# The sum of squares at the start of the FFN: VectorE alone adds what is left, TensorE takes six tiles

**Trace summary.** One profiled execution on the slowest core, in us unless ns is written; L12 is line 12 of the kernel. 1 busy time (PEld: TensorE's weight loads), 2 busy tenths in 40 slices (PEclk: granted clock), 3 DMA queues, 4 the chain that ended last, 5 costly groups with the idle time before them and its releaser, 6 DMA issues.

```text
span 1177.8 us, 14088 instructions; the slowest of 8 cores (1169.8 to 1177.8 us)
## 1 busy us (share of the span) xinstructions
PE 1106.5 (94%) x5080; PEld 512.4 (44%) x5080; DVE 346.4 (29%) x638; ACT 225.9 (19%) x430; POOL 193.8 (16%) x247
## 2 busy tenths in 40 slices
PE   5799849999999999999999984999999999999996
PEld 5544324444444444444443432444444444444442
DVE  4388750101101010101039875321121202020243
ACT  1175330100101010101037532101010101010144
POOL 3044441000000100000035434100100000000000
PEclk9999979999999999999999997999999999999998
DMA  8996005544444444444239800994647474655077
GB/s 134 170 167 108 1 1 88 97 84 73 72 73 72 75 71 82 75 78 73 36 50 166 145 1 0 210 202 72 145 73 153 71 153 75 141 99 118 1 285 286
DMA packets 37027, 120.10 MB, mean 102 GB/s; under 512 B 4864, under 2 KB 5984, under 8 KB 34912
## 3 DMA queue, kind: packets, MB, share of 16 engines
q0 software_dynamic: 22192, 84.82, 44.5%
q1 hardware_dynamic: 14768, 34.39, 7.8%
HBM read 170.45 MB, written 33.55 MB: 173 GB/s over the span
## 4 chain that ended last, share of the span: by engine, by line
PE 88%; DVE 5%; issue 3%; ACT 2%; POOL 2%; DVEq 0%; DMA 0%; ACTq 0%; POOLq 0%
PE ps L714 85%; PE ps L296 3%; POOL acc L943 2%; DVE acc L417 1%; DVE R L406 1%; ACT sqp L596 1%; DVE R L429 1%; DVE R L401 0%; ACT sqd L603 0%; ACT carry L589 0%; DVE bnagg L488 0%; DVE band L267 0%; DMA small_sb<-small 0%; PE ps L799 0%; DVE acc L422 0%
## 5 line engine op out<-in xcount | busy, mean ns | idle before, releaser
L714 PE MATMUL ps<-wr,R 128*128 128x512 bf16 x3136 | 700.3, 382 | 5.4 <-DVE R L406 5.4
L714 PEld LDWEIGHTS ps<-wr,R 128*128 128x128 bf16 x3136 | 308.3, 98 | 382.9 <-issue 18.8
L484 DVE BATCH_NORM_STATS2 bnbuf<-scr 128x6 f32<-128x512 bf16 x128 | 88.8, 694 | 627.0 <-ACT scr L704 626.7
L704 ACT CAST scr<-ps 128x512 bf16<-128x512 f32 x128 | 75.0, 586 | 744.7 <-PE ps L714 744.7
L714 PE MATMUL ps<-R 128*128 128x512 bf16 x960 | 215.4, 379 | 0.0
L714 PEld LDWEIGHTS ps<-R 128*128 128x128 bf16 x960 | 93.9, 98 | 113.3
L919 POOL DMA_DIRECT2D wr<-w x98 | 52.0, 539 | 537.5 <-PE ps L714 535.2
L943 POOL TENSOR_TENSOR acc<-acc,sqp 128x512 f32<-128x512 f32 x76 | 103.3, 1359 | 91.6 <-ACT sqp L596 88.6
L429 DVE TENSOR_TENSOR R<-R,mB 128x1024 bf16<-128x1024 bf16 (+1 forms) x44 | 47.3, 1080 | 23.7 <-ACT mB L619 16.1
L596 ACT ACTIVATE sqp<-R 128x512 bf16<-128x512 bf16 x80 | 49.2, 620 | 8.3 <-POOL acc L943 8.0
L714 PE MATMUL ps<-R,band0b 128*128 128x512 bf16 x128 | 48.4, 383 | 1.1 <-DVE R L406 0.9
(11 more groups left out here) (163 smaller groups left out, 367.8 us busy)
## 6 DMA issues: line engine op xcount, KB each, us to landing
wr<-w POOLq DMA_DIRECT2D x98, 512.0 KB, 5.3
R<-u POOLq DMA_DIRECT2D x16, 1024.0 KB, 31.4
o<-R SPq DMA_DIRECT2D x64, 256.0 KB, 6.0
R<-w POOLq DMA_DIRECT2D x30, 512.0 KB, 5.5
o<-R SPq DMA_DIRECT2D x20, 512.0 KB, 4.0
o<-wr SPq DMA_DIRECT2D x12, 512.0 KB, 4.3
masks<-levels SPq DMA_DIRECT2D x1, 512.0 KB, 5.2
auxb<-lora_bias POOLq DMA_DIRECT2D x15, 34.0 KB, 6.1
```

Source lines behind the costliest of these rows:

```text
L484: V.bn_stats(bnbuf[:, tb * 48 + os * 6:tb * 48 + os * 6 + 6], scr_of(tb, os)).then_inc(v_bn, 1)
L704: S.copy(scr_of(tb, os), ps[tb][:, :]).then_inc(a_ev, 1)
L714: return T.matmul(out, lhsT, rhs, start=start, stop=stop)
```

**Old kernel.**

| what | value |
|---|---|
| time, median of 3 runs | 1179.66 us (1175.01 to 1338.99) |
| the profiled execution's own time / its span | 1178.87 / 1177.8 us |
| TensorE (PE) busy | 1106.5 us, 94% |
| VectorE (DVE), ScalarE (ACT), GpSimd (POOL) busy | 346.4, 225.9, 193.8 us |
| GpSimd's adds of squares (L943) | 76, mean 1359 ns |
| VectorE's adds of squares (L417) | 44, mean 864 ns |
| granted TensorE clock, 135 to 150 us of the span | 1.00 |
| the same, 160 to 171 us / 175 to 195 us | 0.50 / 1.00 |

**Reference program.**

```python
# _L0_attn_ref: y = long convolution of u with the S4 kernel K, + D*u  (along the 4096 axis)
x = _layernorm(x + _L0_attn_ref(x, ...), axis=-1)
# _L0_ffn_ref:
base_out = einsum('bsi,oi->bso', x, W) + b
gates = softmax(einsum('bsi,ei->bse', x, Wr), axis=-1)
proj_r = einsum('bsi,eri->bser', x, A)
lora_mix = einsum('bse,bseo->bso', gates * 2.0, einsum('bser,eor->bseo', proj_r, Bm))
x = _layernorm(x + base_out + lora_mix, axis=-1)
```

**Patch.** For `h1`, 14 squares (not 12) go to GpSimd during the convolution. The other 18 go through three tiles in turn (`sqd` and the two `sqp`, once GpSimd is done with them): twelve are added by VectorE, and six are summed by TensorE with a matrix of ones into the PSUM bank where `chain_ex` then adds the join. `centre` of `h1` comes after the join, partly between the parts of the gates' chain. TensorE's first FFN products (`tb` 1 and 0) no longer wait for the last evictions, and `chain_ex`, `chain_t1` and `chain_t2` have other places among the products.

```diff
         def squares_p(h):
             odd = list(range(1, NCH, 2))
-            return odd if h % 2 == 0 else odd[:12] + [2, 6, 10, 14, 18, 22, 26, 25, 27, 30, 29, 31]
+            return odd if h % 2 == 0 else odd[:14]
         def squares_d(h):
-            return list(range(0, NCH, 2 if h % 2 == 0 else 4))
+            return list(range(0, NCH, 2)) if h % 2 == 0 else list(range(0, 24, 2))
+        def squares_e(h):
+            return [] if h % 2 == 0 else [24, 26, 28, 29, 30, 31]
+        NXS = 18
+        def n_x(h, i):
+            return NXS * (h // 2) + i
+        def x_tile(k):
+            return (sqd, sqp[0], sqp[1])[k % NXS % 3]
...
+            def add_square_x(h, i):
+                V.wait_ge(a_sx, n_x(h, i) + 1)
+                k = 12 * (h // 2) + i
+                if i == 0:
+                    V.wait_ge(pe_ex, h)
+                    V.tensor_copy(acc[1][:, :], x_tile(i)[:, :]).then_inc(v_sx, 1)
+                else:
+                    V.wait_ge(v_sx, k)
+                    V.tensor_add(acc[1][:, :], acc[1][:, :], x_tile(i)[:, :]).then_inc(v_sx, 1)
...
-                for i in range(8):
-                    add_square(h1, i)
+                for i in range(12):
+                    add_square_x(h1, i)
+                join_squares(h1)
+                for i in range(4):
                     centre(h1, 4 * i, 4)
-                join_squares(h1)
                 chain_var(h1)
+                for i in range(4, 6):
+                    centre(h1, 4 * i, 4)
                 chain_logits(h1)
+                for i in range(6, 8):
+                    centre(h1, 4 * i, 4)
                 chain_gates(h1)
...
+            def square_x(h, i):
+                it = (squares_d(h) + squares_e(h))[i]
+                S.wait_ge(v_r, 32 * h + (it ^ 1) + 1)
+                if i < 3:
+                    S.wait_ge(g_sp, n_p(h + 1))
+                    S.wait_ge(v_sd, n_d(h))
+                elif i < 15:
+                    S.wait_ge(v_sx, 12 * (h // 2) + i - 2)
+                else:
+                    S.wait_ge(pe_sx, 6 * (h // 2) + i - 14)
+                S.activation(x_tile(i)[:, :], R[:, rt(h, it)], AF.Square, scale=1.0 if i < 12 else 1.0 / 64).then_inc(a_sx, 1)
...
-                    if c >= 4:
-                        square_p(h1, 2 * c - 7)
-                square_d(h1, 0)
-                square_p(h1, 2)
+                    if c >= 2:
+                        square_p(h1, 2 * c - 3)
+                for i in range(4):
+                    square_x(h1, i)
                 chain_stat(h1)
+                for i in range(4, 6):
+                    square_x(h1, i)
                 chain_mean(h1)
-                for i in range(1, 8):
-                    square_d(h1, 4 * i)
-                    for it in {6: (26, 25, 27), 7: (30, 29, 31)}.get(i, (4 * i + 2,)):
-                        square_p(h1, it)
+                for i in range(6, NXS):
+                    square_x(h1, i)
...
-                mm(ps[7][:, :], invn[:, :], acc[1][:, :], True, True).then_inc(pe_ex, 1)
+                mm(ps[7][:, :], invn[:, :], acc[1][:, :], h % 2 == 0, True).then_inc(pe_ex, 1)
+            def chain_squares(h, first, last):
+                T.wait_ge(a_mB, h + 1)
+                for i in range(first, last):
+                    T.wait_ge(a_sx, n_x(h, i) + 1)
+                    mm(ps[7][:, :], onesb[:, :], x_tile(i)[:, :], i == 12, False).then_inc(pe_sx, 1)
...
                 T.wait_ge(a_cv, 15 * (h1 + 1))
+                first4, last4 = range(4), range(4, 8)
+                ffn(p, 0, 0, (1, 0))
+                stats(h1, 14)
                 T.wait_ge(v_r, 32 * (h1 + 1))
-                first4, last4 = range(4), range(4, 8)
-                ffn(p, 0, 0, (1, 0, 2, 3))
-                stats(h1, 14)
                 stats(h1, 15)
-                ffn(p, 0, 1, (1, 0, 2))
+                ffn(p, 0, 0, (2, 3))
+                ffn(p, 0, 1, (1, 0))
                 chain_mean(h1)
-                ffn(p, 0, 1, (3,))
-                for itg in range(2, 5):
-                    ffn(p, 0, itg, first4)
+                ffn(p, 0, 1, (2, 3))
+                ffn(p, 0, 2, first4)
+                chain_squares(h1, 12, 15)
+                ffn(p, 0, 3, first4)
+                chain_squares(h1, 15, 18)
                 chain_ex(h1)
+                ffn(p, 0, 4, first4)
+                chain_t1(h1)
                 ffn(p, 0, 5, first4)
-                chain_t1(h1)
-                for itg in range(3):
+                for itg in range(2):
                     ffn(p, 0, itg, (4, 5, 6))
                 chain_t2(h1)
-                ffn(p, 0, 3, (4, 5, 6))
+                for itg in range(2, 4):
+                    ffn(p, 0, itg, (4, 5, 6))
```

More of the change, by code:

```diff
@@ L121, in build_nc @@
             sem(n) for n in ("a_cv", "a_sp", "a_sd", "a_cs", "a_st", "a_mB", "a_s", "a_e", "a_aux", "a_ev", "a_l2", "a_tn"))
-        g_sp = sem("g_sp")
+        g_sp, a_sx, v_sx, pe_sx = sem("g_sp"), sem("a_sx"), sem("v_sx"), sem("pe_sx")
         v_cen = [sem(f"v_cen{i}") for i in range(2)]
@@ L155, in n_d @@
         def n_d(h):
-            return sum(len(squares_d(i)) for i in range(h))
+            return 16 * ((h + 1) // 2)
+        def n_x(h, i):
+            return NXS * (h // 2) + i
+        def x_tile(k):
+            return (sqd, sqp[0], sqp[1])[k % NXS % 3]
         mark = {}
@@ L417, in add_square @@
                     V.tensor_add(acc[1][:, :], acc[1][:, :], sqd[:, :]).then_inc(v_sd, 1)
+            def add_square_x(h, i):
[7 more added lines that the diff above has]
+                    V.tensor_add(acc[1][:, :], acc[1][:, :], x_tile(i)[:, :]).then_inc(v_sx, 1)
             def join_squares(h):
                 V.wait_ge(g_sp, n_p(h + 1))
-                V.wait_ge(v_sd, n_d(h + 1))
+                if h % 2:
+                    V.wait_ge(v_sx, 12 * (h // 2 + 1))
+                else:
+                    V.wait_ge(v_sd, n_d(h + 1))
                 V.tensor_add(acc[1][:, :], acc[1][:, :], acc[0][:, :]).then_inc(v_ex, 1)
@@ L427, in centre @@
                 V.wait_ge(a_sp, n_p(h) + 1 + max(k for k, i in enumerate(squares_p(h)) if i < it + n))
-                V.wait_ge(a_sd, n_d(h) + 1 + max(k for k, i in enumerate(squares_d(h)) if i < it + n))
+                if h % 2:
+                    V.wait_ge(a_sx, n_x(h, 1 + max(k for k, i in enumerate(squares_d(h) + squares_e(h)) if i < it + n)))
+                else:
+                    V.wait_ge(a_sd, n_d(h) + 1 + max(k for k, i in enumerate(squares_d(h)) if i < it + n))
                 V.tensor_sub(R[:, rt(h, it, n)], R[:, rt(h, it, n)], grid(mB, 0, (0, n), (1, TT))).then_inc(v_cen[h % 2], n // 2)
```

**Effect.** Change in run time: -3.2%.

| | before | after |
|---|---|---|
| time, median of 4 runs each | 1179.37 us | 1141.14 us (1137.85 to 1141.66) |
| the profiled execution's own time / its span | 1178.87 / 1177.8 us | 1141.66 / 1140.6 us |
| mean granted TensorE clock, slowest core | 0.977 | 0.995 |

The ratio of the times is 0.9682, with a 95% interval of 0.9648 to 0.9716: 37.5 us less, where 32 were forecast; 1141.14 us lies inside the range, near its lower end.

What follows compares the result with a forecast made beforehand. TensorE was taken to bound the kernel (1106.5 of 1177.8 us busy). About 22 us a pass saved, less 5.6 us coming in, gave net 16 a pass, 32 for both: about 1147 us, range 1139 to 1157.

Steps and rivals of the forecast that it cites:

- GpSimd's share: In the sum of squares at each FFN pass's start: GpSimd's share in the squares, not their hand-over, sets the pace.
- The wait for the squares goes: Start of each FFN pass: TensorE no longer stands 15.3 us until VectorE has joined the two sums.
- The reason: VectorE begins at 133.9, and an add takes 0.8 us, because GpSimd is idle: VectorE's late squares: adds begin after two centring steps, twelve end near 143.5, the join near 144.5 us.
- the rival that the hand-over of squares from ScalarE to VectorE sets the pace: At the squares: they still hold TensorE 15 us a pass, about 1183 us; no chance of its own given.
- The gap before the FFN's first product: TensorE's 2.68 us wait for the last eviction, and 1.8 us more in the first 16 products, lie on the path.
- The slower pace behind the wait: After the wait for the join: 18 products at 0.377 us each, the next 36 at 0.216; costs about 2.3 us more.
- What comes in: New costs a pass, together 5.6 us: stall and slower pace at TensorE's squares, six extra products, the second transposes.
- the six products: TensorE's six extra products on squares cost 6 x 0.216 = 1.3 us a pass.
- A stall of 2.7 us at TensorE's squares with 1 us of slower pace: TensorE reaches its squares near 141.7, the later two come about 144.3: 2.7 us stall, perhaps 1 us slower pace.
- The stall at the second transposes: Gates' chain, with centring steps of 1.35 us each between its parts: about 0.6 us at the second transposes.

**Why the prediction was right, and where its sizes were off.**

The change takes 37.5 us away (ratio 0.9682), and the prediction said 32, with 1139 to 1157 as its range. The main cause of the outcome is that VectorE's join of the squares is there before TensorE asks for it: at 142.8 us of the span instead of 167.1, so that TensorE's wait of 15.3 us a pass falls away. What makes the join early is mostly the new order of ScalarE's and VectorE's work: with that order alone in the kernel before (and one more operation of VectorE moved ahead, which adds the identity to a weight tile), and GpSimd still adding twelve squares, the join came at 153.3 us and the kernel took 1147.55 us against 1178.64. That the total came near does not rest on the cause that the prediction names, GpSimd's share: its sum asks when the new adds end, not why the old ones ended late.

- **The wait for the squares goes (15.3 us a pass).** Right. The longest wait of TensorE in that stretch is now 0.5 us.
- **The reason: VectorE begins at 133.9, and an add takes 0.8 us, because GpSimd is idle.** The numbers held (133.4 us, and 0.80 from one add to the next, of which the add is 0.69). With them fell the rival that the hand-over of squares from ScalarE to VectorE sets the pace: it adds 0.1 us. But this account left out why the squares were late before. ScalarE stood 12 us behind the statistics and the mean, with nothing for GpSimd to add, and the centring stood between VectorE's adds. Centring after the join, with ScalarE still late, left a wait of 7.8 us (1166.57 us); with the squares early too it was 1.4 to 1.8 us (1147.55 us). The new split with the old order left 8.2 us a pass (1158.22 us). So neither the split nor GpSimd's absence does it alone; the order does most of it. It also keeps the two engines' adds apart (with it VectorE's late adds took 0.69 us each, where four of seven took 1.64 beside GpSimd's); how much of the gain comes by that, no run separates. What the split adds is not shown by itself. In the first pass the second transposes came 14.7 us earlier with the order alone, and the gap of the next term is worth 3.8 there: together 18.5, and the whole change gained 18.3.
- **The gap before the FFN's first product (2.68 us, and 1.8 us of slower pace).** Right for the kernel after: with TensorE's wait for the last evictions put back ahead of its first FFN products, the second transposes came 3.8 us a pass later and the kernel took 1145.8 and 1146.3 us, 5 to 7 us more. The prediction had 4.5 us a pass, and 0.5 us of waiting for the last eviction stays. This step was argued too lightly, though: as long as the squares bind, a gap ahead of them can be hidden by their wait. No run tried the new first products beside GpSimd's adds, so whether the gap can be saved without the split is open.
- **The slower pace behind the wait (2.3 us).** Right, though not by the figures given for it: 18 products at 0.377 us instead of 0.216 would be 2.9. Two of the 18 are the f32 products on the join, which take 0.43 us each in the kernel after; with that, 2.3 us from start to start is left. In the kernel before the granted clock was 0.50 (1.2 GHz) from 160 to 171 us, during and after the idle time; in the kernel after it is 1.00 (2.4 GHz) all the way from 120 to 170 us.
- **What comes in (5.6 us a pass).** This was the mis-sized term. It measured 2.5 us: 0.84 at TensorE's squares, 1.3 for the six products and 0.35 at the second transposes. That is 6.2 us less in two passes and, with the 1 us lost in rounding 16.5 to 16 and the 1 us of the gap that stays, accounts for the 5.5 us between 32 and 37.5 to within 0.7. A stall of 2.7 us at TensorE's squares with 1 us of slower pace was two waits of 0.42 us and no slower pace. The adds ended 0.8 us sooner than expected: the two centrings ahead of them took 1.18 us each instead of 1.35, probably because GpSimd's last add before them ended at 129.8 instead of 131.7 us, and the first of the twelve is a copy of 0.42 us. And the products on squares start one by one as the tiles come, while the sum counted the wait for the last of them whole. The stall at the second transposes was 0.35 us instead of 0.6.

That the six squares are TensorE's matters little: with VectorE adding all eighteen, TensorE waited 3.1 us for the join, and the kernel took 1142.1 and 1144.9 us, against 1141.14.

**What to carry to other kernels.**

When an engine waits long for the end of a sum, look first at when the sum began and at what stands in the queues of the engines that feed it, before changing who adds: here ScalarE stood 12 us in a fixed order, and moving that work (1147.55 us, from 1178.64) was worth more than quicker adds in the old order (1158.22 us, from 1178.73). When TensorE comes somewhere 15 us earlier, look at the next operations that it takes from another engine's queue: the new order alone lost about 10 us (1157.57 against 1147.55) at an identity add that TensorE had not waited for before. And count waits on several tiles one by one if the work on each can start as it comes.

**What the runs showed of the hardware.**

- A late add of VectorE that began while GpSimd was adding took 1.64 to 1.65 us in the kernel before, and 0.68 us when it began first (143.42 and 146.13 us in its timeline); in the kernel after, where GpSimd is idle, all of them took 0.69 us. With only the order of ScalarE's and VectorE's work changed, GpSimd's adds mostly alternate with VectorE's, and the first five late ones took 1.15 to 1.16 us, where the mean over the kernel before was 1.36. The Trainium skill, "SBUF — State Buffer", section "Who interferes with whom", says that a VectorE instruction with two inputs in SBUF contends with a GpSimd instruction that reads SBUF, and that the order of issue decides who is held; the trace agrees.
- The granted clock kept 1.00 (2.4 GHz) through an idle time of TensorE of 1.4 us, with only the order changed. It was 0.55 over the 3.8 us behind an idle time of 2.7 us (the wait for the last evictions put back) and 0.55 over the 3 us behind one of 3.1 us (VectorE adding all eighteen), most of these stretches at 1.2 GHz. Two rows of the kernel with only the order changed, around its idle 1.4 us, which ends at 154.1 us (columns: window, length; busy time and count of PE, PEld, DVE, ACT, POOL; granted clock; DMA share; GB/s):

```profile
150.00:154.00 4.00, 2.70 (x13) 1.03 (x11) 0.72 (x2) 0.63 (x1) 2.82 (x3) 1.00 0.00 0
154.00:158.00 4.00, 3.89 (x16) 1.76 (x17) 4.00 (x4) 0.58 (x1) 0.00 (x0) 1.00 0.03 6
```

So a wait can cost more than its own length: the 2.68 us gap of the kernel before cost another 1.8 us in the 16 products behind it.
